# Attention and mixture-of-experts layer: two heads in the row halves, centring as products, the gate applied behind the experts

## The diff under test

The kernel is rewritten. Each head's query and key parts fill 48 rows of a half of 64; two more rows of the half hold the maxima, so a pair of heads stands in one column block, one head in rows 0 to 63 and one in rows 64 to 127, and its max products (`ma`, `mb`) and exponent products use a half each. The fixed rows are part of the tile `parts`, so one DMA a pair places 128 rows (8 in place of 16 plus the clearing one), split over two queues. Only the first 128 queries are projected and placed at first; the others follow in two batches (`qr`, `place_rest`). The rotation table is sent as 24 bf16 rows and spread by products. The mean is taken off by a product with I - 1/128, which also comes out transposed, so no norm or transpose stands ahead of the experts; the experts take the centred tokens, and the gate times the deviation scales their outputs (`scale_outputs`), which a product with the identity sums (`total`). The heads' outputs are turned by DVE. Each engine follows a list of its own (`PE_ORDER` and so on), where `fl.n` is n products of 128 x 512 on zeros, 28 in all, ahead of the first values product.

```diff
+
+K_SLOTS = {0: (0, 1, 2), 1: (3, 4), 2: (5,)}
+Q_SLOTS = {0: (1, 3, 5), 1: (2, 4), 2: (0,)}
+SLOTS = 8
+HALF = HEAD * SLOTS
+NEG = 6
...
+REST = ((P, P), (2 * P, 2 * P))
...
+PE_ORDER = """
+fl.8 qr.0 vp.0 wc.0 qr.1 fl.8 ma.0 mb.0 fl.2 ma.1 mb.1 fl.2 ma.2 mb.2 fl.2 ma.3
+mb.3 fl.2 nt.0 ma.4 mb.4 fl.2 ma.5 mb.5 fl.2 nt.1 ma.6 mb.6 ex.0 ex.1 ma.7 mb.7
+ma.8 mb.8 ex.2 ex.3 ma.9 mb.9 ex.4 nt.2 ex.5 ma.10 mb.10 pv.0 ex.6 ma.11 mb.11 ex.7
+ma.12 mb.12 pv.1 ex.8 ex.9 nt.3 ma.13 mb.13 ma.14 mb.14 ex.10 ex.11 ma.15 mb.15 ex.12 ex.13
+pv.2 ex.14 ex.15 ma.16 mb.16 ma.17 mb.17 nt.4 ex.16 ex.17 pv.3 ex.18 ma.18 mb.18 ma.19 ex.19
+mb.19 ex.20 ex.21 pv.4 ex.22 ex.23 ma.20 nt.5 mb.20 ma.21 mb.21 ex.24 cc.0 ex.25 ex.26 ga.0
+ma.22 mb.22 ma.23 mb.23 ex.27 ex.28 pv.5 u0.0 ex.29 ex.30 ma.24 mb.24 u1.0 ma.25 mb.25 pv.6
+nt.6 ex.31 ex.32 ys.0 ex.33 ma.26 mb.26 ma.27 ex.34 mb.27 u2.0 ex.35 pv.7 ex.36 ma.28 mb.28
+ma.29 mb.29 ex.37 y0.0 ex.38 ex.39 pv.8 nt.7 ex.40 ex.41 y1.0 ex.42 ma.30 mb.30 ex.43 ma.31
+mb.31 pv.9 nt.8 ex.44 ex.45 su.0 ex.46 ex.47 pv.10 ex.48 ex.49 nt.9 pv.11 ex.50 ex.51 cc.1
+ex.52 ex.53 ga.1 pv.12 ex.54 ex.55 cc.2 ex.56 ex.57 u2.1 pv.13 ys.1 ex.58 ex.59 ga.2 ex.60
+u2.2 pv.14 ex.61 ex.62 ys.2 ex.63 u0.1 u0.2 pv.15 u1.1 u1.2 y0.1 cc.3 y1.1 u1.3 ga.3
+y0.2 su.1 y1.2 u2.3 u0.3 su.2 y0.3 y1.3 ys.3 su.3
+"""
...
+DVE_ORDER = """
+qm.0 qm.1 rm.0 rm.1 rm.2 rm.3 rm.4 rm.5 rm.6 rm.7 rm.8 rm.9 rm.10 rm.11 rm.12 rm.13
+rm.14 rm.15 rm.16 rm.17 t1.0 rm.18 rm.19 rc.0 om.0 t2.0 rm.20 rm.21 va.0 rm.22 rm.23 si.0
+tp.0 rm.24 ix.0 rm.25 ba.0 pk.0 rm.26 rm.27 t1.1 rm.28 s0.0 rm.29 rc.1 om.1 t2.1 s1.0
+rm.30 rm.31 b2.0 a2.0 no.0 t1.2 rc.2 om.2 t2.2 va.1 si.1 tp.1 ix.1 pk.1 va.2 ba.1
+ba.2 si.2 tp.2 ix.2 pk.2 t1.3 rc.3 om.3 t2.3 s0.1 ca.3 s1.1 va.3 q1.3 s0.2 gd.3
+b2.1 si.3 a2.1 s1.2 bi.3 q2.3 no.1 q0.3 tp.3 ix.3 b2.2 pk.3 a2.2 pa.3 ff.3 s0.3
+no.2 s1.3 ba.3 b2.3 a2.3 no.3
+"""
...
+            def place_rest(b):
+                first, n = REST[b]
+                sp.wait_ge(rest_part2, b + 1)
+                sp.wait_ge(rest_part0, b + 1)
+                sp.wait_ge(rest_part1, b + 1)
+                for j in range(PAIRS):
+                    sp.dma_start(kq_op[:, j, SEQ + first:SEQ + first + n],
+                                 parts_q[2 * HEAD * j:2 * HEAD * (j + 1), :, first:first + n])\
+                      .then_inc(rest_placed[b], 16)
...
-            sp.dma_start(qk_op[SCORE_ROWS:FILL_ROW, :, :, :].rearrange("p h w s -> p h (w s)"),
-                         zero_rows[:, :].unsqueeze(1).to_broadcast([FILL_ROW - SCORE_ROWS, HEADS, 2 * SEQ]))\
-              .then_inc(zeros_placed, 16)
...
+            for j in range(PAIRS):
+                if j % 2 == 0:
+                    sp.dma_start(kq_op[:, j, 0:HEAD_COLS], parts[2 * HEAD * j:2 * HEAD * (j + 1), :, :])\
+                      .then_inc(placed[j], 16)
+            rest = 0
+            for g in range(len(GROUPS)):
+                place_negmax(g)
+                if rest < 2 and g >= rest:
+                    place_rest(rest)
+                    rest += 1
...
+            def filler(n):
+                pe.wait_ge(angles_taken, 2)
+                for _ in range(n):
+                    mm(pv_ps[:, :], warm[:, 0:P], warm[:, :], start=True, stop=True)
...
+            def max_scores(n, w):
+                c, a, i = place(n)
+                j, name = UNIT_PAIRS * a + i, f"mx{2 * (n % 2) + w}"
...
+                    pe.wait_ge(placed[j], 16)
+                elif n % PAIRS == 0 and w == 0 and c <= 2:
+                    pe.wait_ge(rest_placed[c - 1], 16 * PAIRS)
+                take(name)
+                mm(BANK[name], kq_op[HALF * w:HALF * (w + 1), j, SEQ + P * c:SEQ + P * (c + 1)],
+                   kq_op[HALF * w:HALF * (w + 1), j, 0:SEQ], start=True, stop=True).then_inc(max_filled, 1)
+                hand(name, max_taken, n + 1)
...
             def exp_scores(e):
-
-                u, c, a, i = unit_of(e, UNIT_HEADS)
-                h = UNIT_HEADS * a + 2 * (i % UNIT_PAIRS) + i // UNIT_PAIRS
-                if i == 0:
-                    pe.wait_ge(neg_placed[u % 2], 16 * (u // 2 + 1))
-                if e >= 2:
-                    pe.wait_ge(probs_ready, e - 1)
+                c, a, i = place(e // 2)
+                j, w, g = UNIT_PAIRS * a + i, e % 2, group_of(e // 2)
+                if e == 2 * GROUPS[g][0]:
+                    pe.wait_ge(neg_placed[g % 2], 32 * (g // 2 + 1))
+                take(f"ex{w}")
+                rows = slice(HALF * w, HALF * (w + 1))
                 for t in range(CHUNKS):
-                    m = mm(exp_ps[:, e % 2, P * t:P * (t + 1)], qk_op[0:EXP_ROWS, h, 1, P * t:P * (t + 1)],
-                           qk_op[0:EXP_ROWS, h, 0, P * c:P * (c + 1)], start=True, stop=True)
+                    m = mm(exp_ps[:, w, P * t:P * (t + 1)], kq_op[rows, j, P * t:P * (t + 1)],
+                           kq_op[rows, j, SEQ + P * c:SEQ + P * (c + 1)], start=True, stop=True)
                 m.then_inc(exp_filled, 1)
+                hand(f"ex{w}", probs_ready, e + 1)
 
             def values(q):
...
+            def centred(c):
...
+                mm(dst[:, 0:P], centre, tok, start=True, stop=False)
+                pe.wait_ge(ot_done, c + 1)
+                mm(dst[:, 0:P], woc[:, 0, :], ot[:, c, 0:P], start=False, stop=False)
+                mm(dst[:, 0:P], woc[:, 1, :], ot[:, c, P:2 * P], start=False, stop=True).then_inc(ct_filled, 1)
+                if BANKS[c]["cd"] != BANKS[c]["cc"]:
+                    take(BANKS[c]["cd"])
+                mm(dst2[:, P:2 * P], tok, centre, start=True, stop=False)
+                mm(dst2[:, P:2 * P], ot[:, c, 0:P], woc[:, 0, :], start=False, stop=False)
+                mm(dst2[:, P:2 * P], ot[:, c, P:2 * P], woc[:, 1, :], start=False, stop=True).then_inc(cc_filled, 1)
...
+            def up(c, k):
...
+                dst = bank(c, f"u{k}")
+                for i in range(4):
+                    m = mm(dst[:, P * i:P * (i + 1)], upm[:, 4 * k + i, :] if k < 2 else upt[:, i, :], ct_bf[:, c, :],
+                           start=True, stop=True)
+                m.then_inc(up_filled[k], 1)
...
+            def down(c, half):
...
+                dst = bank(c, f"y{half}")
+                for i in range(2):
+                    mm(dst[:, 2 * DIM * i:2 * DIM * (i + 1)], hid[:, c, 2, 2 * half + i, :],
+                       dnt[:, 2 * half + i, :, :].rearrange("p j d -> p (j d)"), start=True, stop=False)
+                    if i == 0:
+                        pe.wait_ge(hid_done[half][c], 1)
+                    for e in (2 * i, 2 * i + 1):
+                        m = mm(dst[:, DIM * e:DIM * (e + 1)], hid[:, c, half, e, :], dnm[:, 4 * half + e, :],
+                               start=False, stop=(e % 2 == 1))
...
+            def total(c):
...
+                mm(dst, ident, base[:, c, :], start=True, stop=False)
+                for half in range(2):
+                    pe.wait_ge(y_scaled, 2 * c + half + 1)
+                    for e in range(4 * half, 4 * half + 4):
+                        m = mm(dst, ident_bf[:, :], scaled[:, c, e, :], start=False, stop=(e == EXPERTS - 1))
+                m.then_inc(sum_filled, 1)
...
+            def scale_outputs(c, half):
+                dve.wait_ge(y_filled, 2 * c + half + 1)
+                dve.wait_ge(factor_done[c], 1)
+                nc.vector.tensor_tensor(
+                    scaled[:, c, 4 * half:4 * half + 4, :], bank(c, f"y{half}").rearrange("p (e d) -> p e d", d=DIM),
+                    factor[:, c, 4 * half:4 * half + 4].unsqueeze(2).to_broadcast([P, 4, DIM]), ALU.mult)\
+                    .then_inc(y_scaled, 1)
```

More of the change, by code:

```diff
@@ new lines, with words @@
+no.2 s1.3 ba.3 b2.3 a2.3 no.3
+"""
+POOL_ORDER = """
+ng.0 xa.0 xb.0 xa.1 xc.0 xb.1 hi.0 lo.0 xc.1 hi.1 lo.1 le.0 hi.2 lo.2 hi.3 lo.3
+hi.4 lo.4 hi.5 lo.5 cb.0 pw.0 e1.0 sq.0 gd.0 hi.6 bi.0 q0.0 lo.6 q1.0 s2.0 sf.0
+pa.0 ff.0 q2.0 hi.7 lo.7 hi.8 lo.8 hi.9 lo.9 v2.0 p2.0 cb.1 e1.1 pw.1 sq.1 gd.1
+bi.1 s2.1 sf.1 pa.1 ff.1 cb.2 pw.2 e1.2 q2.1 sq.2 q2.2 gd.2 bi.2 s2.2 sf.2 q0.1
+pa.2 q0.2 q1.1 q1.2 ff.2 pw.3 sq.3 e1.3 s2.3 v2.1 sf.3 p2.1 v2.2 p2.2 v2.3 p2.3
+"""
+BANKS = (
[4 rows of a table added]
+)
+def words(order):
+    return [(w.split(".")[0], int(w.split(".")[1])) for w in order.split()]
@@ L98, in build_layer, with place, column_group, group_of @@
+def place(step):
+    return step // PAIRS, step % PAIRS // UNIT_PAIRS, step % UNIT_PAIRS
+def column_group(i, w):
+    return i if w == 0 else (i + 2) % UNIT_PAIRS
+def group_of(step):
+    return next(g for g, (first, n) in enumerate(GROUPS) if first <= step < first + n)
+def build_layer(nc, x_t, tab, w_k, w_q, w_v, post, up_main, up_tail, down_main, down_tail, out):
     with ExitStack() as ctx:
@@ L106, in sem, with each @@
             return ctx.enter_context(nc.semaphore(name))
+        def each(name):
+            return [sem(f"{name}{c}") for c in range(CHUNKS)]
         max_ps = psum("max_ps", [P, 4, SEQ])
```

(235 more changed lines are left out.)

1056 lines of the change are left out of this document (437 added, 619 removed), and 8 rows, old and new, of tables (BANKS, HALF_SLOT).

## The program it belongs to

```python
B, S, H = hidden_states.shape            # per core 1, 512, 128; 16 heads of 8
q = q * cos + rotate_half(q) * sin
k = k * cos + rotate_half(k) * sin
attn = jnp.einsum('bhsd,bhtd->bhst', q, k) / scale     # scale = HEAD_DIM ** -0.5
attn = jax.nn.softmax(attn, axis=-1)
out = jnp.einsum('bhst,bhtd->bhsd', attn, v)
x = _layernorm(x + out @ Wo.T)
scores = jax.nn.sigmoid(xf @ gate_w.T)
_, sel = jax.lax.top_k(scores + expert_bias, 2)        # 8 experts, hidden width 176
# each chosen expert: input scaled by its score, bf16; relu squared between up and down
hs = jnp.square(jax.nn.relu(xf @ shared_w_up.T))
shared_out = hs @ shared_w_down.T
x = _layernorm(x + routed_sum + shared_out)
```

## The kernel as it stood

| | |
|---|---|
| time, median of 3 (range) | 132.73 us (132.61 to 132.99) |
| profiled execution, its own time | 131.64 us |
| its span, core 0 (cores 125.5 to 129.6) | 129.6 us |
| busy PE / DVE / ACT / POOL | 92.7 / 72.0 / 55.2 / 34.4 us |
| mean granted TensorE clock, cores | 0.793 to 0.821 |

### One profiled run, no edit

One profiled execution on the slowest core, in us unless ns is written; L12 is line 12 of the kernel. 1 busy time (PEld: TensorE's weight loads), 2 busy tenths in 40 slices (PEclk: granted clock), 3 DMA queues, 4 the chain that ended last, 5 costly groups with the idle time before them and its releaser, 6 DMA issues.

```text
span 129.6 us, 2642 instructions; the slowest of 8 cores (125.5 to 129.6 us)
## 1 busy us (share of the span) xinstructions
PE 92.7 (72%) x1071; PEld 58.9 (45%) x1071; DVE 72.0 (56%) x153; ACT 55.2 (43%) x119; POOL 34.4 (27%) x49
## 2 busy tenths in 40 slices
PE   6908500030377999999999999877888994699970
PEld 2203400000101675555767667556666782577650
DVE  0142870030099966767697898865631367548731
ACT  4001330000000366486766877686693871262520
POOL 8993009800000000000020005203280026367302
PEclk9997775555555559999999999999999999555555
DMA  4997606897520000000000000000000000000000
GB/s 100 176 188 102 143 0 69 116 168 149 138 79 0 1 5 1 0 6 0 1 8 4 5 0 1 5 1 0 5 1 5 0 20 6 20 0 0 20 0 20
DMA packets 5244, 5.07 MB, mean 39 GB/s; under 512 B 1234, under 2 KB 3714, under 8 KB 5234
## 3 DMA queue, kind: packets, MB, share of 16 engines
q1 hardware_dynamic: 4290, 3.58, 13.5%
q0 software_dynamic: 944, 1.35, 7.1%
HBM read 3.25 MB, written 0.26 MB: 27 GB/s over the span
## 4 chain that ended last, share of the span: by engine, by line
PE 51%; DMA 16%; ACT 10%; DVE 10%; issue 6%; SPq 3%; POOL 1%; POOLq 0%
PE exp_ps L364 11%; DMA qk_op<-parts 10%; PE max_ps L342 10%; PE pv_ps L378 10%; ACT probs L545 8%; DMA wqkv_sb<-in_w_qkv 6%; DVE negmax L647 3%; PE max_ps L483 2%; PE max_ps L470 2%; SPq L310 2%; PE max_ps L418 1%; PE max_ps L456 1%; PE max_ps L464 1%; PE max_ps L465 1%; PE max_ps L433 1%
## 5 line engine op out<-in xcount | busy, mean ns | idle before, releaser
L647 DVE TENSOR_REDUCE negmax<-max_ps 128x2 f32<-128x1024 f32 x32 | 38.5, 1221 | 25.2 <-PE max_ps L342 25.0
L545 ACT ACTIVATE probs<-exp_ps 128x512 f32<-128x512 f32 x64 | 34.5, 591 | 15.6 <-PE exp_ps L364 15.3
L342 PE MATMUL max_ps<-qk_op 96*128 96x512 bf16 x64 | 23.3, 455 | 20.1 <-DMA qk_op<-parts 18.7
L364 PE MATMUL exp_ps<-qk_op 98*128 98x128 bf16 x256 | 23.0, 229 | 1.6 <-ACT probs L545 0.3
L364 PEld LDWEIGHTS exp_ps<-qk_op 98*128 98x128 bf16 x256 | 17.0, 101 | 12.5 <-ACT probs L545 6.8
L378 PE MATMUL pv_ps<-probs,v_op 128*32 128x128 f32 x512 | 17.9, 282 | 0.0
L342 PEld LDWEIGHTS max_ps<-qk_op 96*128 96x128 bf16 x64 | 5.4, 108 | 26.6 <-issue 15.8
L798 POOL TENSOR_SCALAR veps<-mv 128x1 f32<-128x1 f32 x8 | 1.5, 190 | 58.3 <-DVE mv L675 58.1
L378 PEld LDWEIGHTS pv_ps<-probs,v_op 128*32 128x32 f32 x512 | 13.7, 113 | 1.0
L537 ACT ACTIVATE negrow<-misc_ps 16x128 bf16<-16x128 bf16 x8 | 2.1, 266 | 27.9 <-PE misc_ps L350 27.9
L839 POOL TENSOR_TENSOR hid<-relu_bf 128x512 bf16<-128x512 bf16 x6 | 6.3, 1052 | 12.4 <-ACT relu_bf L579 12.4
(11 more groups left out here) (125 smaller groups left out, 116.7 us busy)
## 6 DMA issues: line engine op xcount, KB each, us to landing
qk_op<-parts SPq DMA_DIRECT2D x10, 96.0 KB
qk_op<-parts POOLq DMA_DIRECT2D x6, 96.0 KB, 6.3
cos_sin<-in_rope SPq DMA_DIRECT2D x2, 256.0 KB, 5.4
qk_op<-zero_rows SPq DMA_DIRECT2D x1, 512.0 KB, 9.6
xt<-in_x_t SPq DMA_DIRECT2D x1, 256.0 KB, 2.9
xtok<-in_x SPq DMA_DIRECT2D x1, 256.0 KB, 3.2
upm<-in_up_main POOLq DMA_DIRECT2D x1, 256.0 KB, 6.9
dnm<-in_down_main POOLq DMA_DIRECT2D x1, 256.0 KB, 8.2
```

The costliest lines, as they stand in the source:

```text
L342: m = mm(max_ps[:, 2 * (n % 2) + parity, :], qk_op[0:MAX_ROWS, 2 * pair + parity, 0, P * c:P * (c + 1)], qk_op[0:MAX_ROWS, 2 * pair + pari ...
L364: m = mm(exp_ps[:, e % 2, P * t:P * (t + 1)], qk_op[0:EXP_ROWS, h, 1, P * t:P * (t + 1)], qk_op[0:EXP_ROWS, h, 0, P * c:P * (c + 1)], star ...
L545: nc.scalar.activation(probs[:, q % PROB_RING, e % QUAD, :], exp_ps[:, e % 2, :], ACT.Exp, scale=SCALE)\
L647: nc.vector.tensor_reduce(negmax[:, u % 2, pp, :], max_ps[:, 2 * (n % 2):2 * (n % 2) + 2, :], AX.X, ALU.max, negate=True).then_inc(max_tak ...
```

## Measured

The kernel now needs 14.1% less time.

The changed kernel takes 114.24 us (112.98 to 114.60) against 132.98 of the kernel before, a ratio of 0.859 (95% interval 0.855 to 0.863): 18.7 us less. The profiled execution has a span of 112.7 us (cores 108.1 to 112.7).

The account below looks back on a forecast made before the run. Data movement bounds the start, then PE, with ACT to become the middle's limit. 129.6 - 10 - 8 - 3 = 108.6 us of span, about 110.5 of time; predicted 109, between 101 and 117.

Parts of the forecast that it names:

- Start: Before the first values products: fewer placing transfers and inputs over three queues save 15 us, some given back, net 10 us.
- the flow of exponentials full near 35 us: In the start: 16 more placing transfers at about 0.7 us of issue on SP, maxima queued behind, delay full flow.
- The first pair: In the start: projections end near 10 us, parts are ready near 15, first pair of heads placed near 19 or 20.
- The clearing transfer: In the start: removing it and half of the placing transfers was part of the reason for 15 us coming off.
- Middle: Attention's max and exponent products: row halves running beside each other give about 52 us where 60 stood, 8 us less.
- the 12 to 18 forecast: In the middle: PE loses 12 to 18 us of max and exponent products if most pairs overlap.
- ACT was to become the limit in the middle: ACT's 64 exponentials (34.5 us, issue near 38) plus some 12 us of other work become the limit.
- Tail: Rest of the last chunk: transposes, norm and input scaling go, output scaling and summing come; about 17 us against 20.
- The rival, 140 us: Halves run serially and thinner load keeps PE's clock low, adding 30 us to 110.5; slower given 0.03.

## Review

### Why the prediction was right in direction and range, and where it was off

The main cause of the 18.7 us is the new start: only the first 128 queries are placed ahead of the first max products, so that maxima and exponentials begin while the others are on their way. In the median core of the profiled execution the products with the values begin at 39.4 us in place of 46.5: 7.1 us, the largest of three parts; the stretch between the first and the last of these products (the middle) gave 6.4, and what follows (the tail) 4.3. With all queries placed ahead of the first max product the kernel took 126.62 us, 12.4 us more, all of it ahead of the first values product (51.7 us), while the middle (53.1) and the tail (17.6) stayed. About 4.5 us of that is estimated to be a collision of that run's own, a small transfer of maxima that took 6.23 us in place of 1.7 beside the experts' weights, so the split is worth about 8. The rest of the new start, the table spread by PE and the loads over three queues, had the parts ready 2.8 us earlier (15.3 us in place of 18.1), but without the split that bought nothing: the slowest core's max products then began at 35.0 us, against 34.6 in the kernel before, where one pair had run ahead, at 26.6. That run still placed in 24 transfers and waited for all of them; fewer and larger ones in one batch were not tried.

- **Forecast 109 us in 101 to 117; measured 114.24.** Direction and range held. The forecast's own sum came to 110.5, and 109 was named without a reason for the difference. Of the 3.7 us between the sum and the measured time, the stretches of the median core explain 3.2: the start fell short by 2.9 and the middle by 1.6, and the tail gave 1.3 more than forecast.
- **Start, forecast 10 us less, because transfers are removed, with the flow of exponentials full near 35 us.** The step was mis-sized: 7.1 us, with PE idle until 38.4 on the slowest core. The first pair came about as forecast (max products from 20.8 us on in the median core); what was missed is the first of the two later batches of queries. The forecast had counted SP's issue of it (0.6 us for each transfer, the last issued by 33.2) but not its landing, 5.7 us after the last issue, among 0.74 MB of experts' weights. With those loaded from 8.5 us on, PE's pause shrank from 7.9 to 5.3 us in the median core, the values began 1.9 us earlier, and the kernel took 112.28 us (ratio 0.854 beside 0.859, with intervals that meet). Nor did it count the order of SP's list: on the slowest core the parts of that batch were ready at 24.3 us, but SP waited for the first group of maxima and issued the batch from 28.1. With all queries placed ahead, the same eight transfers were issued from 22.1 us and the last had landed by 28.7 in the median core, in place of 35.9. A kernel with only this order changed was not run. The clearing transfer, part of the stated reason, delayed nothing: without it the kernel before took 131.96 us beside 132.56 (ratio 1.005).
- **Middle, forecast 8 us less by row halves that run beside each other.** 6.4 us. The overlap is real but was oversized: max and exponent products fell from 46.3 to 34.0 us busy, which is within the 12 to 18 forecast, but with the same products on all 128 rows, one after the other, they were 42.2 us busy, so that overlap gave 8.2 of the 12.3. The other 4.1 are not overlap, so it is luck that the total met the forecast; a part of them is the clock, which on the slowest core of the changed kernel was at 1.00 from 22 to 32 us, where the kernel before ran its first max products at 0.50. With products on all rows the kernel took 116.91 us, 2.7 us more (4 by the ratio); in the median core 1.8 us of it lie in the middle and 1.3 in the start. The other 4.6 us of the middle are put down to what was rewritten behind the attention and to the orders; no run shows this or tells the two apart. On packing, the Trainium skill, "TensorE: Matmul & The Clock Gate", Part 3, says that small products in different tiles of the array run concurrently. The trace agrees: four max products in a row take 0.43 to 0.54 us at full clock, and 0.86 where all use all 128 rows.
- **ACT was to become the limit in the middle.** It did not: PE is busy for 14.64 of 15 us from 60 to 75 us, DVE for 13.57 and ACT for 12.97. This is the step that failed outright. PE lost 12 us of max and exponent products, but in all it fell only from 92.7 to 88.9 us busy, as it got 9.4 us of fillers and the products for centring and summing; in the middle alone its other products took 16.0 us in place of 15.3.
- **Tail, forecast 3 us less.** 4.3 us, 21.9 to 17.6. Part was not foreseen: on the slowest core the old tail ran at a granted clock of 0.50 from 110.1 us, after PE had been busy for 1.24 us of the 3 from 107 to 110, the new one at 1.00 to 110.9 us. Ten products on zeros in the old tail kept its clock at 1.00 until 114.5 to 122 us (by core) and shortened it by 0.9 us in the trace, with 2.2 us of their own on the chain (by the ratio, 0.8 to 3.8 us). So the clock is a part of the 4.3 us, and its size stays open; the rest goes with the rewritten tail, which no run took apart.
- **The rival, 140 us, if the halves run serially and the clock stays low.** It did not come, but it is close to what happens when both heads use the same 64 rows: the clock then stayed at 0.50 until 69 to 85 us, and the kernel took 136.42 us. On all 128 rows, in the same serial order, it took 116.91; running one after the other is not enough for it.
- **The 28 fillers** were given no gain in the forecast. That was right: without them the clock was 0.50 in place of 1.00 from 22 to 30 us, and the time 113.58 us. DVE's maxima and then the first of the later batches of queries are what that stretch waits for.

### What to carry to other kernels

Look for the smallest piece of data with which the next stage can begin, place that alone, and count the landing of the rest as well as its issue; a bulk load belongs where nothing small is waited for, since moving it only moves the collision. Look too at what stands ahead of a ready transfer in its queue's order. Fillers that hold the clock won nothing where another engine or a transfer ended the wait. When two narrow products are packed into the array, undo the overlap with all rows in use, not with half of them, or the clock is measured in its place.

### What the runs showed of the hardware

With the max and exponent products on rows 0 to 63 alone, PE was busy for 10.00 of 10.00 us from 50 to 60 us and its clock stayed at 0.50 (1.2 GHz), on all cores; with the same products on 128 rows it was at 1.00 (2.4 GHz) with 9.75 us busy. The low clock began at 28 to 33 us and lasted until 69 to 85 us; the same products then ran at 1.00. The cause of the difference inside the chip was not shown. The Trainium skill, "TensorE: Matmul & The Clock Gate", Part 1, says that the clock is gated by how busy PE has been; here a PE that the profile calls fully busy was not given the full clock (12.00 of 12.00 us busy from 38 to 50 us and 19.00 of 19.00 from 50 to 69, on every core), and the measurement decides: in this run the busy time of the profile does not tell the clock.

A transfer of maxima between two tiles took 1.7 us alone (1.5 KB), and 5.0 us (2 KB) and 6.2 us (1.5 KB) when 0.74 MB were on their way from another queue. The Trainium skill, "DMA: Bandwidth & Descriptors", Queues, rings and completion order, says that each DMA engine takes turns between its queues packet by packet; the lengthening agrees with sharing, and no run here shows the turns themselves.
